# Attention over 50 fields by domain: T and values as quarter products, at a pitch of 64 rows

### What is the reference?

```python
B, F, E, H, D = (..., 50, 64, 2, 8)   # HD = 32
keys   = jnp.einsum('bfe,eo->bfo', inputs, W_key)
values = jnp.einsum('bfe,eo->bfo', inputs, W_Value)
querys = jnp.einsum('bfe,beo->bfo', inputs, W_Query_domains[idx])
...
scores = jnp.einsum('bihd,bjhd->bhij', q, k) / np.sqrt(HD)
attn = jax.nn.softmax(scores, axis=-1)
out = jnp.einsum('bhij,bjhd->bihd', attn, v).reshape(b, f, e)
out = relu(out + jnp.einsum('bfe,eo->bfo', inputs, W_Res))
# layer norm over e, with gamma and beta of the sample's domain
out = (out - mean) * jax.lax.rsqrt(var + EPS) * gamma + beta
```

### Which lines change?

T is formed from four products for each chunk, each with 64 rows and 64 columns of the array: `a_sb` no longer holds the zero halves, and x is read from `xbd` (own halves) and from a new tile `xsw` (halves exchanged). The values come from two products for each pair, one for each sample, with 64 rows and 50 columns; the second sample's results lie at partition 64 instead of 50, and with them the probabilities' columns, so `e_sb` has a pitch of 64, the transposes carry 114 columns and the attention product contracts over 114 rows. `xbd` and `xsw` are loaded in two batches an iteration (chunks 0 to 2, chunks 3 and 4) in place of one load pair for each chunk. Gamma and beta are gathered once a block instead of once an iteration. The permutation of the gathered input (`xint`) moves from ScalarE to GpSimd. The input's transposes come in three lumps of 4, 3 and 3 in one bank instead of two lumps of 5 in two banks, and TensorE's and ScalarE's orders within a turn change.

```diff
-XT_LUMPS = [(0, 5), (5, 5)]
+XT_LUMPS = [(0, 4), (4, 3), (7, 3)]
+X_LOADS = [(0, 3), (3, 5)]
+X_LOAD_OF = [0, 0, 0, 1, 1]
...
-        a_sb = sb("a_sb", [P, U, H, 2, E])
+        xsw = sb("xsw", [P, U, PC, F])
+        a_sb = sb("a_sb", [P, U, H, E])
...
-        e_sb = sb("e_sb", [P, U, W])
+        e_sb = sb("e_sb", [P, U, 2 * PC, E])
...
+            def load_x(t, g):                                  # SyncE
+                lo, hi = X_LOADS[g]
+                p0 = chunk(t, lo) % (U * ITS * 2) * PC
+                for s in range(2):
+                    mine, other = slice(s * E, (s + 1) * E), slice((1 - s) * E, (2 - s) * E)
+                    px = bass.ds(p0, (hi - lo) * PC)
+                    sp.dma_start(xbd[mine, lo:hi, :, s, :].rearrange("p u q j -> p (u q) j"), xt[mine, px, :]
+                                 ).then_inc(xb_in[g], 16)
+                    sp.dma_start(xsw[mine, lo:hi, :, :].rearrange("p u q j -> p (u q) j"), xt[other, px, :]
+                                 ).then_inc(xb_in[g], 16)
...
-                        if u == 0 and "xt_on" in on:
-                            sp.wait_ge(S["xt_ev"], t * 2)
-                        ge(sp, S["s_mm"], c - 4)
-                        ge(sp, S["v_mm"], c - 4)
-                        for s in range(2):
-                            r = slice(s * E, (s + 1) * E)
-                            sp.dma_start(xbd[r, u, :, s, :], xt[r, pairs(c), :]).then_inc(xbd_in[u], 16)
-                    if u == 0 and "bk" in on:
+                    if "front" in on and u == 1:
+                        sp.wait_ge(S["xt_ev"], t // ITS * (ITS * 3))
+                        sp.sem_inc(S["sp_go"], 1)
+                        ge(sp, S["v_mm"], (t - 5) * U - 2)
+                        load_x(t, 0)
+                    if u == 3 and "bk" in on:
...
+                    if "front" in on and u == 4:
+                        ge(sp, S["v_mm"], (t - 5) * U)
+                        load_x(t, 1)
...
+                    if u == 1 and "xt" in on:                  # GpSimd
+                        pool.wait_ge(S["x_in"], (t + 1) * 32)
+                        pool.sem_inc(S["pool_go"], 1)
+                        ge(pool, S["xt_mm"], t * 3)
+                        pool.sem_inc(S["pool_go"], 1)
+                        nc.gpsimd.tensor_copy(xint[0:NP, :, :, :].rearrange("p f s e -> p s f e"), xin[0:NP, :, :, :]
+                                              ).then_inc(S["xc_done"], 1)
...
-                    if u == 2 and "ln" in on:                  # gather of gamma and beta
+                    if u == 2 and "block" in on:
...
                         for s in range(2):                     # ScalarE, values
+                            r = slice(s * E, s * E + F)
                             last = nc.scalar.activation(
-                                vbd[0:TOK, b, :, :, s, :],
-                                ps_v[0:TOK, 0:PC * E].rearrange("p (q h d) -> p q h d", q=PC, h=H),
-                                ACT.Copy, scale=vmask[0:TOK, s:s + 1])
+                                vbd[r, b, :, :, s, :],
+                                ps_v[r, 0:PC * E].rearrange("p (q h d) -> p q h d", q=PC, h=H), ACT.Copy)
...
-                        for h in range(H):                     # TensorE, T
-                            last = nc.tensor.matmul(ps_t[:, h * HW_:(h + 1) * HW_],
-                                                    a_sb[:, u, h, :, :].rearrange("p s e -> p (s e)"),
-                                                    xt[:, pairs(c), :].rearrange("p q f -> p (q f)"),
-                                                    start=True, stop=True)
+                        for r, e in ((0, 0), (1, 1), (0, 1), (1, 0)):
+                            k = slice(r * E, (r + 1) * E)
+                            xs = xbd[k, u, :, e, :] if r == e else xsw[k, u, :, :]
+                            last = nc.tensor.matmul(ps_t2[e * E:(e + 1) * E, r, 0:HW_], a_sb[k, u, r ^ e, :], xs,
+                                                    start=True, stop=True)
...
-                        for q in range(PC):                    # TensorE, values
-                            last = nc.tensor.matmul(ps_v[0:TOK, q * E:(q + 1) * E],
-                                                    xbd[:, b, q, :, :].rearrange("p s j -> p (s j)"), wv[:, :],
-                                                    start=True, stop=True)
+                        for q in range(PC):
+                            for s in range(2):
+                                k = slice(s * E, (s + 1) * E)
+                                last = nc.tensor.matmul(ps_v[s * E:s * E + F, q * E:(q + 1) * E],
+                                                        xbd[k, b, q, s, :], wv[k, :], start=True, stop=True)
...
-                            last = nc.tensor.transpose(ps_pt[0:TOK, q * TOK:(q + 1) * TOK],
-                                                       e_sb[0:TOK, b, q * TOK:(q + 1) * TOK], ident[0:TOK, 0:TOK])
+                            last = nc.tensor.transpose(
+                                ps_pt[0:ROWS, q * TOK:(q + 1) * TOK], e[:, q * 2 * E:q * 2 * E + ROWS],
+                                ident[0:TOK, 0:TOK])          # ROWS = 114
```

More of the change, by code:

```diff
@@ L41 @@
 TOK = 2 * F
+ROWS = E + F
 W = PC * TOK
@@ L76, in over, with over_blocks @@
                 body(t, on)
+def over_blocks(eng, windows, body):
+    for lo, hi, on in windows_to_spans(windows):
+        t = lo
+        while t < hi:
+            first = (t - 12) % ITS == 0 and "ln" in on
+            n = (hi - t) // ITS
+            if first and n > 1:
+                with eng.Fori(0, n) as i:
+                    for r in range(ITS):
+                        body(i * ITS + (t + r), on | {"block"} if r == 0 else on)
+                t += n * ITS
+            else:
+                body(t, on | {"block"} if first else on)
+                t += 1
 def ge(eng, sem, value):
@@ L104, in sem @@
             return ctx.enter_context(nc.semaphore(name))
-        ps_t, ps_s, ps_pt, ps_v, ps_y, ps_bk = (
+        ps_s, ps_pt, ps_v, ps_y, ps_bk, ps_xt = (
             ctx.enter_context(nc.psum_tensor(n, [P, 512], F32))
-            for n in ("ps_t", "ps_s", "ps_pt", "ps_v", "ps_y", "ps_bk"))
-        ps_xt = ctx.enter_context(nc.psum_tensor("ps_xt", [P, 2, 512], F32))
-        a_banks = [(ps_xt[:, 0, :], ps_xt[:, 1, :]), (ps_y, ps_bk)]
+            for n in ("ps_s", "ps_pt", "ps_v", "ps_y", "ps_bk", "ps_xt"))
+        ps_t2 = ctx.enter_context(nc.psum_tensor("ps_t2", [P, 2, 512], F32))
+        ps_t = ps_t2[:, 0, :]
+        a_banks = [(ps_t2[:, 1, :], ps_xt), (ps_y, ps_bk)]
         ident = sb("ident", [P, P])
@@ L198, in build @@
         gdom_f = xtf[0:1, o0:o0 + NG].bitcast(I32)
-        assert TOK < P and NG <= U * W and o0 + NG <= F * RING
+        assert ROWS < P and NG <= U * 2 * PC * E and o0 + NG <= F * RING
         names = """ids_in w_in wk_in_s wvr_in gb_in_s gb_done gdom_in samp oh_done perm_mm pool_c
@@ L210, in build @@
         a_in = [sem(f"a_in{b}") for b in range(U)]
-        xbd_in = [sem(f"xbd_in{b}") for b in range(U)]
+        xb_in = [sem(f"xb_in{g}") for g in range(len(X_LOADS))]
         block = ctx.enter_context(nc.Block())
@@ L236, in _ @@
             for s in range(2):
-                sp.dma_start(wv[s * E:(s + 1) * E, :], w_v).then_inc(S["wvr_in"], 16)
-                for h in range(H):
-                    c0 = h * E + s * HD
+                for r in range(H):
+                    h = r ^ s
+                    c0 = r * E + s * HD
+                    sp.dma_start(wv[s * E:(s + 1) * E, r * HD:(r + 1) * HD],
+                                 w_v[:, h * HD:(h + 1) * HD]).then_inc(S["wvr_in"], 16)
                     sp.dma_start(wres[s * E:(s + 1) * E, c0:c0 + HD],
@@ L283, in body @@
                                                       bass.ds(j // ITS % 2 * NP, NP)]).then_inc(S["y_in"], 16)
-            over(sp, {"front": FRONT, "xt_on": (0, NI + 1), "seventh": (6, 7), "bk": BK, "first bk": (11, 12)}, body)
+                    if "front" in on and u == 4:
+                        ge(sp, S["v_mm"], (t - 5) * U)
+                        load_x(t, 1)
+            over(sp, {"front": FRONT, "seventh": (6, 7), "bk": BK,
+                      "first bk": (11, 12)}, body)
         @block.gpsimd
@@ L387, in body @@
                             bounds_check=D - 1, oob_is_err=False).then_inc(S["g_in"], 16)
-                    if u == 2 and "x" in on:
-                        pool.wait_ge(S["xc_done"], t + 1)
-                        x_list(t + 1)
+                    if u == 3 and "x" in on:
+                        gather_x(t + 1)
                     if u == 3 and "ln" in on:
@@ L406, in body @@
                         nc.gpsimd.tensor_tensor(r, y, c, ALU.mult).then_inc(S["rstd_done"], 1)
-                    if u == 3 and "x" in on:
-                        gather_x(t + 1)
                     if u == 4 and "ln" in on:
```

(119 more changed lines are left out.)

65 lines of the change are left out of this document (25 added, 40 removed).

### What did one profiled run look like?

One profiled execution on the slowest core, in us unless ns is written; L12 is line 12 of the kernel. 1 busy time (PEld: TensorE's weight loads), 2 busy tenths in 40 slices (PEclk: granted clock), 3 DMA queues, 4 the chain that ended last, 5 costly groups with the idle time before them and its releaser, 6 DMA issues.

```text
span 8421.7 us, 288439 instructions
## 1 busy us (share of the span) xinstructions
PE 8107.8 (96%) x91083; PEld 7204.0 (86%) x91083; DVE 6155.1 (73%) x10882; ACT 6153.4 (73%) x12245; POOL 6049.8 (72%) x6948
## 2 busy tenths in 40 slices
PE   6999999999999999999999999999999999999995
PEld 4888888888888888888888888888888888888884
DVE  5677777777777777777777777777777777777775
ACT  2777777777777777777777777777777777777773
POOL 1577777777777777777777777777777777777776
PEclk8999999999999999999999999999999999999997
DMA  1444444444444445444444444444444444444442
GB/s 46 109 132 134 132 133 132 134 132 135 131 135 130 134 132 135 131 134 132 133 133 132 133 132 132 132 133 132 134 131 134 132 134 132 133 132 134 132 126 78
DMA packets 1899855, 1080.88 MB, mean 128 GB/s; under 512 B 1600560, under 2 KB 1811896, under 8 KB 1899827
## 3 DMA queue, kind: packets, MB, share of 16 engines
q1 hardware_dynamic: 1783667, 639.34, 29.8%
q0 software_dynamic: 116160, 441.18, 18.0%
HBM read 238.21 MB, written 216.28 MB: 54 GB/s over the span
## 4 chain that ended last, share of the span: by engine, by line
PE 68%; DMA 12%; SPq 11%; issue 4%; ACT 3%; DVE 1%; POOL 1%; ACTq 0%; POOLq 0%; DVEq 0%
PE ps_t L731 15%; PE ps_s L773 12%; PE ps_y L742 11%; DMA a_sb<-a_tab 11%; PE ps_v L790 10%; PE ps_y L797 6%; PE ps_xt L754 5%; PE ps_pt L783 5%; SPq L275 5%; PE ps_bk L764 3%; SPq L282 3%; ACT xt L651 3%; SPq L264 2%; PE ps_y L695 0%; ACTq L651 0%
## 5 line engine op out<-in xcount | busy, mean ns | idle before, releaser
L356 POOL TENSOR_TENSOR e_sb<-e_sb,sm 100x500 f32<-100x500 f32 x1650 | 1850.2, 1121 | 1251.7 <-DVE sm L552 1243.4
L564 DVE TENSOR_REDUCE mx<-ps_s 100x10 f32<-100x500 f32 x1650 | 1115.2, 676 | 1538.4 <-PE ps_s L773 1426.0
L731 PE MATMUL ps_t<-xt,a_sb 128*128 (+1 forms) x6600 | 1695.2, 379 | 139.0 <-DMA a_sb<-a_tab 138.1
L773 PE MATMUL ps_s<-xbd,t_sb 128*100 128x100 f32 x16500 | 1777.9, 255 | 0.0
L790 PE MATMUL ps_v<-wv,xbd 128*100 128x64 f32 x16500 | 1678.8, 249 | 0.0
L773 PEld LDWEIGHTS ps_s<-xbd,t_sb 128*100 128x100 f32 x16500 | 1604.7, 168 | 37.6
L671 ACT ACTIVATE e_sb<-e_sb 100x500 f32<-100x500 f32 x1650 | 1022.6, 620 | 818.4 <-DVE e_sb L569 774.2
L790 PEld LDWEIGHTS ps_v<-wv,xbd 128*100 128x100 f32 x16500 | 1587.0, 168 | 0.0
L658 ACT ACTIVATE pt_sb<-ps_pt 100x500 f32<-100x500 f32 x1650 | 968.5, 587 | 818.7 <-PE ps_pt L783 735.1
L731 PEld LDWEIGHTS ps_t<-xt,a_sb 128*128 128x128 f32 x6600 | 1228.7, 190 | 387.6 <-issue 256.0
L742 PEld LDWEIGHTS ps_y<-pt_sb,vbd 100*64 100x64 f32 x33000 | 1095.5, 137 | 531.0 <-issue 529.8
(11 more groups left out here) (105 smaller groups left out, 9317.9 us busy)
## 6 DMA issues: line engine op xcount, KB each, us to landing
a_sb<-a_tab SPq DMA_DIRECT2D x1650, 128.0 KB, 2.1
xbd<-xt SPq DMA_DIRECT2D x3300, 62.5 KB, 2.2
yst<-yt SPq DMA_DIRECT2D x330, 625.0 KB, 4.0
xin<-in_x,x_idx POOLq DMA_INDIRECT x660, 3.9
out_y<-o_sb,o_idx POOLq DMA_INDIRECT x660
gb_sb<-gb_scratch,g_idx POOLq DMA_INDIRECT x330, 3.8
xt<-in_w_q SPq DMA_DIRECT2D x1, 128.0 KB, 3.0
g_tab<-gdom_scratch SPq DMA_DIRECT2D x5, 6.4 KB
```

What stands on the lines that cost most here:

```text
L356: nc.gpsimd.tensor_tensor(v, v, r, ALU.mult).then_inc(S["e_norm"], 1)
L564: nc.vector.tensor_reduce(out=mx[0:TOK, b, :], in_=sv, axis=AX_X, op=ALU.max).then_inc(S["max_done"], 1)
L731: last = nc.tensor.matmul(ps_t[:, h * HW_:(h + 1) * HW_], a_sb[:, u, h, :, :].rearrange("p s e -> p (s e)"), xt[:, pairs(c), :].rearrange( ...
L773: last = nc.tensor.matmul(ps_s[0:TOK, q * TOK:(q + 1) * TOK], t_sb[:, BUF3[b], q, :, :].rearrange("p h i -> p (h i)"), xbd[:, b, q, :, :]. ...
```

### What were the times without the change?

| | before |
|---|---|
| median of 3 runs | 8423.83 us |
| profiled execution | 8423.83 us, span 8421.7 us |
| granted TensorE clock, mean | 0.989 of full speed |
| TensorE share in the chain that ended last | 68%, transfers 12%, SyncE's issuing 11% |
| bytes moved by DMA | 1080.88 MB in 1899855 packets, mean 128 GB/s |

### What did the forecast say?

The prediction took TensorE as the bound (busy 8107.8 of 8421.7 us). Saving 1120 us gives 7300; 80 us for wider transposes and 50 of stalls bring it to 7430 us, range 7000 to 7950.

### What happened to the run time?

Slower: a run takes 7.4% more time than it did.

The changed kernel takes 9046.14 us (median of 4 runs, 9038.04 to 9052.86) for 8423.64 us before: 1.0738 times as long, 95% interval 1.072 to 1.0757. It was predicted to be faster, at 7430 us.

What follows compares the result with a forecast made beforehand.

Steps and rivals of the forecast that it cites:

- T at half its time and the values at 0.65 us: On TensorE, T's four quarter products run at once, 0.47 us for 0.94; the values drop from 0.86 to an estimated 0.65.
- The other products stay as they are: In TensorE's turn, only T and the values get shorter; no cost for other products except 80 us for wider transposes.
- 1120 us: TensorE's total saving from shorter T and values: 0.68 us from each of 1650 chunks.
- 80 for wider transposes: On TensorE, transposes of the probabilities carry 114 columns for 100, an estimated cost of 80 us.
- Later loads of x and bursts of GpSimd: 50 us of stalls in all: On TensorE, some GpSimd bursts, together with loads of x that land later, cause stalls of some 50 us.
- GpSimd's permutation at 2.4 us: 330 permutations, 1.28 us each on ScalarE, cost GpSimd perhaps 2.4 each; its busy time rises to about 6550 us.
- The strongest way to be slower: the quarters run one after another: On TensorE, T's quarters do not overlap: T takes 1.88 us, the kernel about 9970 us; slower at all had chance 0.08.

### Why was the prediction wrong?

**The cause.** The change makes T read x from tiles that transfers fill in every iteration (`xbd`, and `xsw` with the halves exchanged), where T used to read `xt` directly, and it releases the first batch only when the values of chunk 2 of the iteration before are formed. In an iteration read from the trace the four transfers of the batch were there 9.0 us later, and TensorE had 6.8 us of other work. At the start of each block of five iterations the release waits for the eviction of x instead, and TensorE's wait is 4.0 us on average, for 2.3 inside a block. The mean is 2.61 us an iteration, 861 us over 330 iterations. With the same bytes in three smaller batches, released earlier, and nothing else changed, the kernel took 8133.24 us for 9046.14, 3.4% less than the kernel before: batches that land too late for their first reader turned a gain into a loss.

The account in us for each iteration, from 2000 to 8000 us. The iterations are counted by the transposes of the output, ten in each; here their groups in the kernel before and the kernel after, each in a fence of its own:

```profile
L764 PE MATMUL ps_bk<-perm_id,yst 128*125 128x128 f32 x2430 | 410.5, 283 | 0.0
```

```profile
L847 PE MATMUL ps_bk<-perm_id,yst 128*125 128x128 f32 x2250 | 424.8, 303 | 0.0
```

So 6000 us hold 243 iterations before and 225 after (251.7 with three batches). TensorE's busy time in the same stretch, before and after:

```profile
2000.00:8000.00 6000.00, 5898.83 (x66762) 5256.09 (x66760) 4451.33 (x7768) 4518.47 (x8982) 4442.35 (x5100) 1.00 0.49 133
```

```profile
2000.00:8000.00 6000.00, 5293.68 (x77680) 4461.95 (x77675) 4557.64 (x7202) 4050.86 (x8330) 4196.72 (x4592) 0.95 0.52 133
```

| us an iteration | before | after | after, x in three batches |
|---|---|---|---|
| whole iteration | 24.69 | 26.67 | 23.84 |
| TensorE busy | 24.28 | 23.53 | 22.71 |
| standing still for x | 0 | 2.61 | 0.40 |
| standing still otherwise | 0.42 | 0.53 | 0.72 |
| granted clock | 1.00 | 0.95 | 0.99 |

TensorE's busy time shrinks by 24.28 - 22.71 = 1.57 us, which is put down to the products (the engines' new orders changed with them and were not tried alone); the slower clock costs 23.53 - 22.71 = 0.82, the same instructions at 0.95 for 0.99; the wait for x costs 2.61, and the rest 0.11. The sum is 1.97 us an iteration, 650 us in 330 of them, for 622 measured.

Point by point:

- *T at half its time and the values at 0.65 us.* Right: 0.47 us for 0.94, and 0.65 for 0.86. The 0.65 was an estimate between two bounds, so that it was hit exactly is in part luck. The Trainium skill says in "TensorEngine Tiling (Array Packing)", Key Properties, that different tiles of the array can load weights and multiply in parallel; the trace agrees, the four quarters of T together took half the time of the two full products.
- *The other products stay as they are.* Wrong, and this term of the sum was mis-sized: instead of 1120 us, less 80 for wider transposes, TensorE's busy time shrank by 1.57 us x 330 = 520 us. A product of the same shape takes longer beside one of another tile shape: the scores behind the attention product, 1.06 us with the quarter products after them for 0.96 with transposes after them (and 0.88 in the kernel before where transposes stand on both sides); the residual 0.53 behind the new values, 0.47 behind the old ones, 0.43 behind the output's transposes. The transposes of the probabilities in front of the attention product took 0.52 for 0.43, with 14 more columns. The same section of the skill says that a change of tiling mode drains TensorE. The direction agrees with the rows of the scores and the residual; no run here shows a drain by itself, and for the transposes none separates it from the 14 extra columns.
- *Later loads of x and bursts of GpSimd: 50 us of stalls in all.* This is the step that failed. The prediction put the later loads, together with bursts of GpSimd, at one lump of 50 us, and did not follow one batch from its release to its first reader. The wait cost 861 us, and the slow clock that came after the waits some 270 (0.82 x 330). Before, a chunk's x was released by the chunk five before it, and its first reader was the score product a turn later than T. With the loads of the kernel before put in the same two batches, and T left on `xt`, TensorE did not wait at all and the kernel took 8201.54 us.
- *Fewer transfers of x.* The prediction has no term for a gain from them. The run just named changes only what SyncE issues and when, and it took 0.9744 times the kernel before; the quarter products with x in three batches took 0.9659 times. So most of that gain comes without the quarter products: an iteration took 24.00 us in the one, all of it work, and 23.84 in the other, of which 1.12 were spent standing still.
- *GpSimd's permutation at 2.4 us.* It took 1.27 us (1.28 on ScalarE), and GpSimd's busy time rose only from 6049.8 to 6167.1 us. TensorE waited for it for 24.9 us in 6000, so its load was no direct cause.
- *The strongest way to be slower: the quarters run one after another.* It did not happen; the kernel became slower in another way, by a wait.

That the exchanged copies are not too many for the queue was shown by the three batches, which move them all in 8133.24 us. That they make a batch land later was shown by leaving them out with the release as it is: the wait fell from 588 to 131 us in 6000, and the kernel took 8140.87 us. With all transfers and the release as they are, but TensorE's wait put behind four of the five score products, it took 8511.22 us. So both together make the loss: four transfers, released so late. What stays open is how much of the 0.06 to 0.10 us on each neighbouring product is due to the change of tile shape, and how the gain of the three batches divides between their earlier release and their smaller size.

### What carries over to other kernels?

When a product is given a new operand that a transfer fills, follow that transfer from the event that releases its buffer to its first reader, and hold the time that it needs against the work that the engine has in between. The busy share of the transfer queue did not show it here: it was 35.7% with two batches and 36.3% with three. A batch is released by the last of its buffers and read first by the first of its readers, so a larger batch shortens the time at both ends; smaller ones cost the issuing engine (with 26 transfers an iteration, x loaded by the chunk, SyncE hardly waited for anything but the start of a block, TensorE waited for a transfer of the output, and the kernel took 8601.4 us; with 18 it took 8133.24). And a gain that is read from one product is to be checked against its neighbours in the engine's order, where some of it is given back.

### What did the runs show of the hardware?

A gap costs TensorE more than its length when the granted clock falls with it. After 3.8 us without work it was 0.50, that is 1.2 GHz, for the next 6.0 us, and ten passes of the scores took 1.96 us for 1.10; after one gap of 2.2 us it stayed at 1.00, after another its mean over 5 us was 0.66. From 2000 to 8000 us of the changed kernel its mean over the next 5 us was below 0.95 after all 45 waits at the start of a block (4.0 us on average) and after 104 of the 180 others (under 3.0 us). With three batches it fell to a mean of 0.66 over 4.9 us after only 1.92 us. So the length of the last gap alone does not tell.

VectorE can be held by GpSimd. With the permutation on GpSimd a tiny operation of VectorE (20 elements on each of 125 partitions, a median of 164 ns before) took 1969 ns in the median in the changed kernel. It ends as GpSimd's copy ends; a line from VectorE's timeline and one from GpSimd's, kernel after:

```profile
4010.11 1.98 DVE L623 TENSOR_SCALAR lhalf<-lsq 125x20 f32<-125x20 f32 x1
```

```profile
4010.78 1.28 POOL L416 COPY xint<-xin 125x1280 f32<-125x1280 f32 x1
```

The Trainium skill says in "SBUF — State Buffer", Who interferes with whom, that such an operation of VectorE can contend with GpSimd for a shared pair of ports, and that the loser is blocked altogether. This pair of rows agrees (both end by 4012.1 us), and VectorE's busy time rose from 6155.1 to 6756.6 us. With three batches of x the median was 225 ns in a kernel that has the same permutation, so it depends on how the two fall together. It was not the main cause of the slowdown: from 2000 to 8000 us TensorE was idle for 706.3 us, and 705.4 of them ended with the transfer of x, the eviction of x or the probabilities, none with VectorE; and with TensorE's wait put behind four score products the median was 1969 ns as well while the time fell by 535 us. The chain of waits that leads to TensorE's gap at 4025 to 4029 us, at the start of a block, passes through the very operation of the first row, so the hold may lengthen such a wait; no run here shows by how much.
